# A transformer block on one core: attention groups written out, the maxima turned by TensorE, and two groups in one output bank

## The chip, the core and the metric

The kernel runs on one core of a Trainium2 chip. A core has TensorE (matmuls, written to the banks of PSUM), VectorE, ScalarE, GpSimd and SyncE, which here only issues DMAs. The engines run their own instruction streams in order and wait for each other by semaphores. The metric is the device time of one execution in microseconds; lower is better. The profile comes from one execution that the hardware profiler recorded.

## The reference

The block has two halves on x of 2 x 512 rows of 256. The first is attention with 32 query heads over 8 key heads of 8 columns; the second is a top-1 mixture of 8 experts. The change touches the attention only:

```python
mod = (_silu(c) @ wmod).reshape(2, 6, 1, -1)          # sa, ca, ga, sb, cb, gb
h = _layernorm(x) * (1 + ca) + sa
Q, K, V = heads(h @ Wq.T + bq), heads(h @ Wk.T + bk), heads(h @ Wv.T + bv)
Q, K = _rope(Q, K)                                     # 4 query heads share one K, V head
scores = einsum('bhqd,bhkd->bhqk', Q, K) / sqrt(8)
attn = einsum('bhqk,bhkd->bhqd', softmax(scores), V)
x = x + ga * (attn @ Wo.T + bo)
h = _layernorm(x) * (1 + cb) + sb
x = x + gb * moe_top1(h)                               # gate, dispatch, gelu experts, combine
```

## The kernel before, in words

A *group* is one key head of one batch with its 4 query heads: 16 groups (`NG`), each with 512 tokens, cut into 4 blocks of 128 (`TB`), here called quarters 0 to 3 of a period. K and Q stand split into a high and a low part, 32 rows a head, in `kx` and `qx`, which have four slots, so that one f32r matmul over 64 rows gives exact scores. Two halves of TensorE's rows hold two query heads each.

For each group the kernel makes scores twice. First with queries on the partitions: `max_scores` (L1115) fills one of two bank pairs `max_pair` with two heads, and VectorE's `take_max` (L764) reduces 128x1024 to two negated maxima; there are 8 such pairs a group, two a quarter. Then with keys on the partitions: `exp_scores` (L1127) makes 16 tiles of 128x512 in a ring of three banks, ScalarE's exponential (L630) takes each into `probs`, and `values` (L1135) multiplies V, with a column of ones for the denominators, by them into one output bank. The maxima reach the second scores as two extra rows of `qx`. For this VectorE splits them into two parts (`split_max`, L772 and L774), turns 32x32 blocks (`turn_shift`, L781), and SyncE writes the blocks into `qx` by DMA (`load_shift`, L356), eight DMAs a group, since each turned block of 32 tokens lies on partitions of its own.

At the end of a group ScalarE copies the output bank to `osb` (L638), TensorE transposes it into a bank of a max pair (L1141), and VectorE divides by the denominators (`norm`, L791 and L793). VectorE also copies each group's V into one of four slots `vs` (L785).

The order is written out by hand. In a quarter of period g TensorE issues exponential 0, a maximum pair, exponential 1, a pair, exponential 2, the values of the quarter before, exponential 3. The maxima run 6 quarters ahead of the exponentials: quarters 0 and 1 of period g take the last two quarters of group g+1, quarters 2 and 3 the first two of g+2. The split and turn of g+1 stand at the end of quarter 1. The first exponential of a period waits for `shift_in`. SyncE's queue has, a period: four loads of group g+3, the eight DMAs of g+1, and 1 MB of expert weights. Period 0 and periods 13 to 15 are straight code; 1 to 12 are a hardware loop of three turns of four periods. Before period 0 TensorE makes the first 12 maximum pairs with the second batch's projections between them (`second_batch`); in periods 14 and 15 and behind it works on the first batch's output product, norm and gate (`first_batch`), and the experts follow.

## Time and profile before

| | us |
|---|---|
| median of 3 runs (lowest to highest) | 361.13 (360.64 to 362.47) |
| the profiled execution, its own time | 361.12 |
| its span, first to last instruction | 359.4 |
| TensorE matmul busy | 313.1 |
| VectorE busy | 234.3 |
| ScalarE busy | 169.5 |
| GpSimd busy | 97.5 |

Busy times overlap, as the engines work side by side; matmuls are pipelined, so TensorE's busy share is no measure of how near its peak it is. Where an engine stood, the profile names what ended its wait. An idle engine costs time only where its work is what others wait for.

### The profile page before, as it was taken

How to read it: one execution, taken by the hardware profiler on the slowest of the kernel's cores; microseconds unless marked ns; L12 is line 12 of the kernel's file. 1: busy time of each engine (PE TensorE's matmuls, PEld its weight loads, DVE VectorE, ACT ScalarE, POOL GpSimd, SP SyncE). 2: the span in 40 equal slices, each digit the busy share in tenths (PEclk: the TensorE clock that was granted, in tenths of full speed). 3: DMA queues.
4: the chain of work that ended last, by engine and by line, in shares of the span. 5: the costliest groups of instructions: out<-in, count | busy, mean ns of one | idle time of the engine just before them, and what ended most of it. 6: DMA issues, size and time to landing. Idle time of an engine off the chain costs nothing.

```text
span 359.4 us, 5694 instructions
## 1 busy us (share of the span) xinstructions
PE 313.1 (87%) x1759; PEld 164.8 (46%) x1759; DVE 234.3 (65%) x408; ACT 169.5 (47%) x312; POOL 97.5 (27%) x100
## 2 busy tenths in 40 slices
PE   7799969978894988988898898889998879999991
PEld 4342334323331333333333333334554569999991
DVE  6746886876892767977887797877375732223231
ACT  1014215755672756777677677767561111111110
POOL 6442595639970000000000000000010662232222
PEclk9599995998996989999999999999999899999998
DMA  7618526565339051454245235303030417501100
GB/s 226 224 34 262 130 44 235 147 198 161 92 108 239 10 162 43 121 161 133 40 153 160 64 101 161 118 14 107 3 117 0 166 52 227 177 30 46 35 25 25
DMA packets 27131, 40.88 MB, mean 114 GB/s; under 512 B 5669, under 2 KB 18757, under 8 KB 26986
## 3 DMA queue, kind: packets, MB, share of 16 engines
q1 hardware_dynamic: 24826, 33.70, 30.9%
q0 software_dynamic: 2288, 6.96, 6.4%
q8 instruction: 10, 0.16, 0.2%
q14 instruction: 7, 0.06, 0.1%
HBM read 30.28 MB, written 10.53 MB: 114 GB/s over the span
## 4 chain that ended last, share of the span: by engine, by line
PE 40%; DVE 21%; SPq 19%; DMA 9%; issue 7%; ACT 1%; POOL 1%; DVEq 0%; POOLq 0%; ACTq 0%
SPq L356 18%; DVE sb_negmax L764 13%; DMA sb_qx<-sb_shift_rows 8%; PE max_pair L1377 8%; PE bank L1392 8%; PE bank L1127 5%; PE bank L1135 4%; PE max_pair L1115 2%; PE bank L1039 2%; DMA mod_scratch<-sb_experts 1%; PE max_pair L1010 1%; DVE sb_negparts L772 1%; PE max_pair L1155 1%; PE bank L1338 1%; PE max_pair L1182 1%
## 5 line engine op out<-in xcount | busy, mean ns | idle before, releaser
L764 DVE TENSOR_REDUCE sb_negmax<-max_pair 128x2 f32<-128x1024 f32 x128 | 150.7, 1219 | 43.4 <-PE max_pair L1115 42.7
L630 ACT ACTIVATE sb_probs<-bank 128x512 f32<-128x512 f32 x256 | 137.3, 602 | 68.8 <-PE bank L1127 67.5
L1127 PE MATMUL bank<-sb_qx,sb_kx 64*128 64x512 f32 x256 | 98.5, 478 | 24.3 <-DMA sb_qx<-sb_shift_rows 24.2
L1127 PEld LDWEIGHTS bank<-sb_qx,sb_kx 64*128 64x128 f32 x256 | 41.9, 195 | 97.3 <-ACT sb_probs L630 72.1
L1115 PE MATMUL max_pair<-sb_kx,sb_qx 62*128 62x512 f32 x256 | 66.2, 463 | 4.6 <-DVE sb_attn L793 2.3
L1135 PE MATMUL bank<-sb_probs,sb_vs 128*9 128x512 f32 x512 | 70.1, 621 | 0.0
L522 POOL TENSOR_TENSOR sb_rstd<-sb_rstd,sb_minus_half 128x4 f32<-128x4 f32 x2 | 2.1, 1028 | 172.0 <-DVE sb_rstd L706 172.0
L1115 PEld LDWEIGHTS max_pair<-sb_kx,sb_qx 62*128 62x128 f32 x256 | 30.1, 198 | 23.7 <-DVE sb_negmax L764 12.2
L1377 PE MATMUL max_pair<-sb_attn,sb_experts 128*128 128x128 f32 x256 | 29.8, 276 | 0.6 <-DVE sb_attn L964 0.6
L1377 PEld LDWEIGHTS max_pair<-sb_attn,sb_experts 128*128 128x128 f32 x256 | 29.5, 192 | 1.0 <-issue 0.7
L1392 PE MATMUL bank<-sb_experts,sb_late 128*128 128x256 f32 x128 | 29.0, 380 | 0.0
L668 ACT ACTIVATE sb_late<-max_pair 128x512 f32<-128x512 f32 x16 | 9.6, 597 | 41.1 <-PE max_pair L1377 41.1
L1392 PEld LDWEIGHTS bank<-sb_experts,sb_late 128*128 128x128 f32 x128 | 23.7, 190 | 2.9
L562 POOL DMA_INDIRECT out<-sb_o_sbuf,sb_token_of x8 | 8.1, 1009 | 36.0 <-DVE sb_token_of L969 24.0
L1135 PEld LDWEIGHTS bank<-sb_probs,sb_vs 128*9 128x9 f32 x512 | 7.7, 89 | 21.8 <-ACT sb_probs L630 12.4
L1010 PE MATMUL max_pair<-sb_ident 128*128 128x512 f32 x18 | 13.5, 875 | 3.4 <-DVE sb_rstd L706 1.8
L995 DVE TENSOR_TENSOR sb_o_sbuf<-bank,sb_late 128x256 f32<-128x256 f32 x8 | 3.4, 424 | 18.4 <-PE bank L1392 18.4
L638 ACT COPY sb_o_sbuf<-bank 128x512 f32<-128x512 f32 x16 | 9.4, 588 | 7.1 <-PE bank L1135 6.4
L974 DVE COPY sb_attn<-bank 128x256 f32<-128x256 f32 x7 | 3.0, 425 | 14.2 <-PE bank L1355 14.2
L1039 PE MATMUL bank<-sb_attn,sb_experts 128*128 128x512 f32 (+1 forms) x20 | 10.0, 623 | 0.5 <-ACT sb_attn L579 0.5
L588 ACT ACTIVATE sb_experts<-bank,sb_bkq 128x512 f32<-128x512 f32 (+1 forms) x5 | 3.4, 686 | 14.3 <-PE bank L1039 14.3
L469 POOL TENSOR_TENSOR sb_experts<-sb_experts 64x512 f32<-64x512 f32 (+1 forms) x4 | 5.1, 1275 | 18.5 <-ACT sb_experts L594 10.9
(166 smaller groups left out, 286.6 us busy)
## 6 DMA issues: line engine op xcount, KB each, us to landing
sb_experts<-w_in SPq DMA_DIRECT2D x16, 1024.0 KB, 5.8
sb_qx<-qx_scratch SPq DMA_DIRECT2D x32, 128.0 KB, 4.8
sb_kx<-kx_scratch SPq DMA_DIRECT2D x32, 64.0 KB, 4.7
sb_qx<-sb_shift_rows SPq DMA_DIRECT2D x128, 2.0 KB
qx_scratch<-sb_experts POOLq DMA_DIRECT2D x3, 512.0 KB, 4.4
routed_scratch<-sb_experts POOLq DMA_DIRECT2D x1, 1040.0 KB, 7.2
sb_probs<-routed_scratch SPq DMA_DIRECT2D x8, 130.0 KB, 2.3
sb_x<-x_in SPq DMA_DIRECT2D x2, 512.0 KB, 4.4
```

The lines of the kernel that those rows point to most:

```text
L356: sp.dma_start(rows_h[:, r], shift_rows[from_row:from_row + PARTS * PAIRS * TB, buf, :]).then_inc(shift_in[u], 16)
L630: nc.scalar.activation(probs[:, j % 2, i, :], exp_bank[EXP_RING[G * j + i]][:], ACT.Exp, scale=SCALE).then_inc(exp_done, 1)
L638: nc.scalar.copy(osb[:], o_bank[:]).then_inc(o_saved, 1)
L668: nc.scalar.activation(gelu[:, e % 2, k * FT // 2:(k + 1) * FT // 2, :].rearrange("p f s -> p (f s)"), bank[2 * (e % 2) + k][:], ACT.Gelu_ ...
L764: nc.vector.tensor_reduce(negmax[:, buf, :, i, j], max_pair[turn][:], AX_X, ALU.max, negate=True).then_inc(slot_taken, 1)
L1010: nc.tensor.matmul(bank[to][:, 0:blocks * P].rearrange("p (t q) -> p t q", t=blocks), ident[:], ident[:].unsqueeze(1).to_broadcast([P, blo ...
L1039: last = nc.tensor.matmul(bank[PROJ_BANK[n]][0:r, :], wkqv_sb[:, c, lo:lo + r], hT[:, c, b * T:(b + 1) * T], start=(c == 0), stop=(c == DC ...
L1115: last = nc.tensor.matmul(max_pair[turn][:, h, :], qx[rows_h, slot, i, j * P:(j + 1) * P].bitcast(F32R), kx[rows_h, slot, :].bitcast(F32R) ...
L1127: nc.tensor.matmul(exp_bank[EXP_RING[n]][:], kx[rows_h, slot, j * P:(j + 1) * P].bitcast(F32R), qx[rows_h, slot, i // HALVES, :].bitcast(F ...
L1135: last = nc.tensor.matmul(o_bank[32 * i:32 * i + HD + 1, :], vs[:, slot, j, :], probs[:, j % 2, i, :], start=(j == 0), stop=(j == TB - 1))
L1377: last = nc.tensor.matmul(bank[2 * (e % 2) + k][:, f * P:(f + 1) * P], w1_sb[e][:, c, f0:f0 + P], routedT[:, c, e * CAP:(e + 1) * CAP], st ...
L1392: last = nc.tensor.matmul(bank[4 + e % 2][:, 0:D], gelu[:, e % 2, f, :], w2_sb[e][:, f, :], start=(f == 0), stop=(f == FT - 1))
```

## The change

- The loops over periods are gone on every engine: each period is written out, with slot and tile numbers from two tables (`slot_no_of`, `tile_no_of`) that are built in the order of issue.
- `turn_shift` moves from VectorE to TensorE: a transpose of the 128x32 split maxima into the next tile of the exponential ring, in quarter 1 between the values and exponential 3. ScalarE copies the 32x128 result to `shift_rows` behind exponential 2 of that quarter. For group 0 the turn goes to `last_bank` before the loop.
- `load_shift` is two DMAs of 16 rows of 128 tokens instead of eight of 16 rows of 32.
- The maxima run 7 quarters ahead; `split_max(g+1)` comes behind quarter 0. A quarter's order on TensorE is now: exponential 0, maximum pair, exponentials 1 and 2, values of the quarter before, exponential 3, second maximum pair, its two halves in the other order.
- Two groups share the output bank: the V operand has 18 columns (`WIDE`), nine of them zero, read straight from a padded `vx`, so that an even group adds to columns 0 to 8 and the odd one behind it to 9 to 17. Output copy, transposes and norm come once for two groups, in the next even period. The copies of V to `vs` are gone.
- `vx` is cleared to zero and its ones are set by a second operation; `ga_bo` lies in another buffer; SyncE itself waits for the rows in DRAM where TensorE did; GpSimd waits for the last values before it clears the row slots.

The core of the diff:

```diff
-            def load_shift(buf, u):
-
-                for h in range(HALVES):
-                    rows_h = qx[BASE[h] + SHIFT_ROW:BASE[h] + BROWS, u, :, :].rearrange(
-                        "a i (q r t) -> a r (i q) t", q=TB, r=P // 32)
-                    for r in range(P // 32):
-                        from_row = 32 * r + h * PARTS * PAIRS * TB
-                        sp.dma_start(rows_h[:, r], shift_rows[from_row:from_row + PARTS * PAIRS * TB, buf, :]
-                                     ).then_inc(shift_in[u], 16)
+            def load_shift(g):
+
+                n = PARTS * PAIRS * TB
+                for h in range(HALVES):
+                    sp.dma_start(qx[BASE[h] + SHIFT_ROW:BASE[h] + BROWS, g % SLOTS, :, :].rearrange(
+                        "a i (q t) -> a (i q) t", q=TB), shift_rows[h * n:(h + 1) * n, g % 2, :]
+                        ).then_inc(shift_in[g % SLOTS], 16)
...
+            def save_shift(g):
+
+                act.wait_ge(tile_filled, tile_no_of["shift", g] + 1)
+                if g >= 2:
+                    act.wait_ge(shift_in[(g - 2) % SLOTS], 16 * HALVES * ((g - 2) // SLOTS + 1))
+                nc.scalar.copy(shift_rows[:, g % 2, :],
+                               exp_bank[tile_no_of["shift", g] % 3][0:PARTS * G * TB, 0:P]).then_inc(tile_taken, 1)
...
-            nc.vector.memset(vx[:], 1.0).then_inc(consts, 1)
+            link(nc.vector.memset(vx[:], 0.0))
+            nc.vector.memset(v_cols[:, :, :, HD:HD + 1], 1.0).then_inc(consts, 1)
...
+            def period(g):
+
+                for j in range(TB):
+                    if maxima_of(g, j)[0] < NG:
+                        take_max(*maxima_of(g, j), 0)
+                    if j == 1 and g > 0 and g % 2 == 0:
+                        norm(g // 2 - 1, max_pair[slot_no_of["out", g // 2 - 1] % 2][:, 0, :])
+                    if maxima_of(g, j)[0] < NG:
+                        take_max(*maxima_of(g, j), 1)
+                    if j == 0 and g + 1 < NG:
+                        split_max(g + 1)
...
+            def transpose_max(to):
+
+                return nc.tensor.transpose(to[0:PARTS * G * TB, 0:P],
+                                           negparts[:].rearrange("p h a i j -> p (h a i j)"), ident[:])
+
+            def turn_shift(g):
+
+                n = tile_no_of["shift", g]
+                pe.wait_ge(neg_done, g + 1)
+                pe.wait_ge(tile_taken, n - 2)
+                transpose_max(exp_bank[n % 3]).then_inc(tile_filled, 1)
+
+            def values(g, j):
+
+                pe.wait_ge(tile_taken, exps_taken_to(g, j))
...
+                at = (g * TB + j) * WIDE + (0 if g % 2 else HD + 1)
                 for i in range(G):
-                    last = nc.tensor.matmul(o_bank[32 * i:32 * i + HD + 1, :], vs[:, slot, j, :],
-                                            probs[:, j % 2, i, :], start=(j == 0), stop=(j == TB - 1))
+                    last = nc.tensor.matmul(o_bank[32 * i:32 * i + WIDE, :], vx[:, at:at + WIDE],
+                                            probs[:, j % 2, i, :], start=(j == 0 and g % 2 == 0),
+                                            stop=(j == TB - 1 and g % 2 == 1))
                 last.then_inc(pv_done, 1)
...
                     if j == 0:
-                        pe.wait_ge(shift_in[slot], 16 * SHIFT_DMAS * (it + (1 + v) // 4 + 1))
-                    for_exp(0)
+                        pe.wait_ge(shift_in[g % SLOTS], 16 * HALVES * (g // SLOTS + 1))
+                    if j == 1 and g + 2 < NG:
+                        pe.wait_ge(qk_in[(g + 2) % SLOTS], 32 * HALVES * ((g + 2) // SLOTS + 1))
+                    exp_scores(g, j, 0)
                     for_max(0)
-                    for_exp(1)
+                    exp_scores(g, j, 1)
+                    exp_scores(g, j, 2)
+                    if j > 0:
+                        values(g, j - 1)
+                    elif g > 0:
+                        values(g - 1, TB - 1)
+                    if j == 1 and g > 0 and g % 2 == 0:
+                        n = slot_no_of["out", g // 2 - 1]
+                        pe.wait_ge(o_saved, g // 2)
+                        pe.wait_ge(slot_taken, n - 1)
+                        transpose_o(max_pair[n % 2][:, 0, :]).then_inc(slot_filled, 1)
+                    if j == 1 and g + 1 < NG:
+                        turn_shift(g + 1)
+                    exp_scores(g, j, 3)
                     for_max(1)
...
-            for n in range(PAIRS * TB, PAIRS * TB + TB):
-                max_scores(n, n % PAIRS, 1, n // PAIRS - TB, n % PAIRS)
-                second_batch(n - TB)
+            for n in range(AHEAD):
+                for i in range(PAIRS):
+                    max_scores(1, n, i)
+                    if (n, i) == (0, 0):
+                        pe.wait_ge(neg_done, 1)
+                        transpose_max(last_bank).then_inc(first_turned, 1)
+                    if n < TB // 2:
+                        second_batch(TB + PAIRS * n + i)
```

## Rows read from the trace of the kernel before

**Rows 1.** Page, chain that ended last: lines with their shares of the span.

```profile
SPq L356 18%; DVE sb_negmax L764 13%; DMA sb_qx<-sb_shift_rows 8%; PE max_pair L1377 8%; PE bank L1392 8%; PE bank L1127 5%; PE bank L1135 4%; PE max_pair L1115 2%; PE bank L1039 2%; DMA mod_scratch<-sb_experts 1%; PE max_pair L1010 1%; DVE sb_negparts L772 1%; PE max_pair L1155 1%; PE bank L1338 1%; PE max_pair L1182 1%
```

**Rows 2.** Stretches: length, busy (count) of PE, PEld, DVE, ACT, POOL; clock, DMA, GB/s.

```profile
53.92:67.32 13.40, 12.93 (x56) 5.67 (x57) 10.22 (x12) 8.43 (x16) 8.84 (x8) 0.66 0.49 161
...
141.91:154.38 12.47, 11.20 (x69) 4.33 (x69) 10.40 (x14) 9.00 (x17) 0.00 (x0) 1.00 0.41 117
...
192.06:204.54 12.48, 11.21 (x69) 4.33 (x69) 10.40 (x14) 9.00 (x17) 0.00 (x0) 1.00 0.38 117
...
229.41:241.79 12.38, 11.18 (x68) 4.25 (x68) 10.38 (x14) 8.97 (x17) 0.00 (x0) 1.00 0.28 87
...
241.79:254.89 13.10, 13.00 (x77) 6.05 (x78) 7.07 (x13) 9.07 (x17) 0.00 (x0) 1.00 0.24 81
```

**Rows 3.** Timeline, period 10: start, us, engine, line, work, idle before, what ended it.

```profile
198.14 5.23 SPq L356 DMA_DIRECT2D sb_qx<-sb_shift_rows  x8
...
204.54 0.49 PE L1127 MATMUL bank<-sb_qx,sb_kx 64*128 64x512 f32 x1 [1.06 <-DMA sb_qx<-sb_shift_rows]
```

**Rows 4.** Chain that ended last, in order of time: start, us, what.

```profile
106.99 5.80 DMA sb_qx<-sb_shift_rows
...
140.13 1.66 DMA sb_qx<-sb_shift_rows
...
240.09 1.66 DMA sb_qx<-sb_shift_rows
```

**Rows 5.** Timeline, period 10, TensorE and ScalarE in a plain quarter.

```profile
200.39 0.50 PE L1127 MATMUL bank<-sb_qx,sb_kx 64*128 64x512 f32 x2
...
200.92 2.06 ACT L630 ACTIVATE sb_probs<-bank 128x512 f32<-128x512 f32 x4 [0.80 <-PE bank L1127]
...
201.57 0.50 PE L1127 MATMUL bank<-sb_qx,sb_kx 64*128 64x512 f32 x1
...
202.00 1.04 PE L1135 MATMUL bank<-sb_probs,sb_vs 128*9 128x512 f32 x8
...
202.98 0.50 PE L1127 MATMUL bank<-sb_qx,sb_kx 64*128 64x512 f32 x1
```

**Rows 6.** Timeline, period 10, VectorE: quarters 0 and 1 and what follows them.

```profile
192.82 4.62 DVE L764 TENSOR_REDUCE sb_negmax<-max_pair 128x2 f32<-128x1024 f32 x4 [1.79 <-PE max_pair L1115]
...
197.48 0.17 DVE L772 CAST sb_negparts<-sb_negmax 128x16 fp32r<-128x16 f32 x1
...
197.69 0.17 DVE L774 TENSOR_TENSOR sb_negparts<-sb_negmax,sb_negparts 128x16 f32<-128x16 f32 x1
...
198.03 0.23 DVE L791 RECIPROCAL sb_rden<-max_pair 128x16 f32<-128x16 f32 x1
...
198.40 0.29 DVE L793 TENSOR_TENSOR sb_attn<-max_pair,sb_rden 128x128 f32 x1
```

**Rows 7.** Groups by line: busy us, mean ns, idle before.

```profile
L781 DVE STREAM_TRANSPOSE sb_shift_rows<-sb_negparts 128x32 f32<-128x32 f32 x16 | 3.4, 212 | 0.9
...
L662 ACT COPY sb_attn<-bank 128x128 f32<-128x128 f32 x1 | 0.3, 265 | 6.6 <-PE bank L1338 6.6
```

**Rows 8.** Timeline, period 10: four transposes and the exponential behind them.

```profile
197.31 0.66 PE L1141 MATMUL max_pair<-sb_ident,sb_o_sbuf 128*128 128x128 f32 x4
...
197.90 0.50 PE L1127 MATMUL bank<-sb_qx,sb_kx 64*128 64x512 f32 x1
```

**Rows 9.** Timeline, start of the kernel and the stretch before period 0.

```profile
3.18 0.54 DVE L686 MEMSET sb_vx<- 128x576 f32 x1
...
3.75 1.31 DVE L690 TENSOR_SCALAR sb_c_exp<-sb_c_exp 128x4 f32<-128x4 f32 x1
...
44.67 1.05 DVE L772 CAST sb_negparts<-sb_negmax 128x16 fp32r<-128x16 f32 x1
```

**Rows 10.** Timeline, TensorE in period 0: exponential 2 of two quarters.

```profile
58.16 0.63 PE L1127 MATMUL bank<-sb_qx,sb_kx 64*128 64x512 f32 x1
...
62.02 0.79 PE L1127 MATMUL bank<-sb_qx,sb_kx 64*128 64x512 f32 x1
```

More of the change, by code:

```diff
@@ L396, in _ @@
                          ).then_inc(cols_in, 16)
-            with sp.Fori(0, TURNS) as it:
-                for v in range(SLOTS):
-                    period(it, v)
-            period(TURNS, 0, load=False)
-            period(TURNS, 1, load=False, expert=False)
+            for g in range(1, NG):
+                period(g)
             x1_v = x1_dram.rearrange("(t p) d -> p t d", p=P)
@@ L625, in period, with save_o @@
+            def save_o(pair):
+                act.wait_ge(pv_done, 2 * TB * (pair + 1))
+                nc.scalar.copy(osb[:], o_bank[:]).then_inc(o_saved, 1)
+            for g in range(NG):
                 for j in range(TB):
                     for i in range(G):
-                        act.wait_ge(b_done, 16 * g + 4 * j + i + 1)
-                        if i == 0 and not (v == 3 and isinstance(it, int) and j < 2):
-                            act.wait_ge(pv_done, 4 * g + j - 1)
-                        nc.scalar.activation(probs[:, j % 2, i, :], exp_bank[EXP_RING[G * j + i]][:], ACT.Exp,
-                                             scale=SCALE).then_inc(exp_done, 1)
@@ L632, in period @@
-                        if (j, i) == (0, 2) and not (v == 3 and isinstance(it, int)):
-                            save_o(4 * g)
-            def save_o(steps):
-                act.wait_ge(pv_done, steps)
-                nc.scalar.copy(osb[:], o_bank[:]).then_inc(o_saved, 1)
-            period(-1, 3)
-            with act.Fori(0, TURNS) as it:
-                for v in range(SLOTS):
-                    period(it, v)
-            for v in range(3):
-                period(TURNS, v)
-            save_o(4 * NG)
+                        n = tile_no_of["exp", g, j, i]
@@ L798, in period @@
-            def period(it, v, second=True, third=True):
-                g = 4 * it + 1 + v
-                first = isinstance(it, int) and it == -1
-                for j in range(TB):
-                    ahead, jj, take = 1 + j // 2, (j + 2) % TB, (second, third)[j // 2]
-                    if j == 2 and take:
-                        dve.wait_ge(neg_done, g + 1)
-                    for i in range(PAIRS):
-                        if take:
-                            turn = i if first else (v + (j > 1) + i) % 2
-                            take_max(max_slot(g + ahead, jj, i), turn, (v + 1 + ahead) % 2, jj, i)
-                        if (j, i) == (1, 1) and second:
-                            split_max(g + 1, (v + 2) % 2)
-                            turn_shift(g + 1, (v + 2) % 2, None if first else v, it + 1)
-                        if (j, i) == (1, 1) and second and not first:
-                            norm(g - 1, it, v, max_pair[v % 2][:, 0, :])
-                        if (j, i) == (3, 0) and second:
-                            copy_v(g + 1, (v + 2) % SLOTS)
-                if not second:
-                    norm(g - 1, it, v, bank[0])
@@ L834, in _ @@
+            for n in range(TB + AHEAD):
+                for i in range(PAIRS):
+                    take_max(n // TB, n % TB, i)
+                if n == TB - 1:
+                    split_max(0)
+                if n == TB:
+                    save_v(1)
             dve.wait_ge(rot_copied, 3)
             nc.vector.memset(o_bank[:], 0.0).then_inc(o_clear, 1)
-            period(-1, 3)
-            with dve.Fori(0, TURNS) as it:
-                for v in range(SLOTS):
-                    period(it, v)
@@ L844, in residual @@
+            for g in range(NG - 1):
+                period(g)
             def residual(k, from_banks):
@@ L930, in _ @@
             nc.vector.tensor_copy(attnT[2], bank[1][:]).then_inc(aT_by_dve, 1)
-            period(TURNS, 2, second=False, third=False)
             normalise(0, h2, rstd2_done, h2_norm)
@@ L1118, in max_scores @@
                 last.then_inc(slot_filled, 1)
-            def exp_scores(slot, j, i, before):
-                n = G * j + i
-                back = next(d for d in range(1, G * TB) if EXP_RING[(n - d) % (G * TB)] == EXP_RING[n])
-                if not (isinstance(before, int) and before + n < back):
-                    pe.wait_ge(exp_done, before + n - back + 1)
-                rows_h = slice(BASE[i % HALVES], BASE[i % HALVES] + BROWS)
-                nc.tensor.matmul(exp_bank[EXP_RING[n]][:], kx[rows_h, slot, j * P:(j + 1) * P].bitcast(F32R),
-                                 qx[rows_h, slot, i // HALVES, :].bitcast(F32R),
-                                 start=True, stop=True).then_inc(b_done, 1)
```

292 lines of the change are left out of this document (143 added, 149 removed).

## The prediction

> **What bounds the kernel now.** I read three views in this order: the chain that ended last, the stretches of the attention loop period by period, and then one period of it engine by engine. In the chain, the largest single line is L356 on SyncE's queue with 18%, the issue of the maxima's rows into `sb_qx`; DMA of the same rows has 8% and the maxima L764 have 13% [rows 1]. So a fifth of the time hangs on a transfer of 16 KB a group. I call "period g" the stretch from the first exponential scores of group g to those of g+1. Periods 0 to 13 take 53.92 to 241.79, 187.87 us or 13.4 each; the eight from 141.91 to 241.79 (first and last in [rows 2]) take 12.4 to 12.7 with the full clock, the earlier ones more, with a granted clock of down to 0.66 [rows 2]. No engine fills a period: VectorE is busy 10.4 of 12.48, ScalarE 9.0 [rows 2].
>
> In period 10 the reader sees why. VectorE has the last part of the next group's maxima split and turned at 198.1; SyncE then issues eight DMAs in 5.23 us, the last lands 1.66 us after its issue, and TensorE starts the next period at 204.54 after standing 1.06 us [rows 3, 4]. VectorE stands after that too, for lack of scores. That wait is one limit. The one just behind it is a loop between TensorE and ScalarE, which rows 5 show in an undisturbed quarter: exponential 3 is issued at 200.39, ScalarE takes it from 200.92 for some 0.52 to 0.60 (four in 2.06), its bank comes free, exponential 2 of the next quarter starts at 201.57, the values at 202.00, exponential 3 again at 202.98 [rows 5]. That is 2.59 us a quarter, 10.3 a period, with the clock full and no DMA in it.
>
> **The change, part by part.** *Shift rows.* VectorE's block transpose (0.21, [rows 7]) and eight DMAs go; a TensorE transpose into a tile of the exponential ring, a ScalarE copy of 32x128 and two DMAs come. Issue: 0.65 a DMA [rows 3], so 1.3 instead of 5.2. ScalarE's copy: 0.27, that of 128x128 [rows 7]. Landing: 1.66, at worst 5.80 [rows 4]. The maxima also run a quarter further ahead (7 quarters instead of 6 before period 0), so the split comes at the end of quarter 0 rather than 1. Exponential 3 of quarter 0 stands about 2.25 into a period (a loop of 2.58 less the 0.33 in which a maximum pair goes ahead of the next exponential 0). The turn follows the values one loop later, at 4.8; its output is there at 5.2, copied at 5.5, both DMAs issued at 6.9, landed at 8.5. The next period needs them at 10.6. So the transfer leaves the path with 2.1 us to spare. SyncE's loads of group g+3 (four, ahead of it in the queue) are issued at the period's start and don't reach it; the expert chunk stays behind it. In front of the turn TensorE now waits for the split: VectorE gets the last pair some 0.76 after exponential 3, needs 1.155 for it and 0.42 for the split [rows 6], and is done 2.35 after it, 0.2 before the turn is due. If late, exponential 3 and the second maximum pair queue behind it, and ScalarE behind these.
>
> *What is late next: the loop of 2.58 us.* Its terms stay: three ring banks, values behind exponential 2. The other placing of the maximum pairs costs and gives nothing in it, since they lie where exponential 2 waits for ScalarE. The turn adds to quarter 1 on TensorE. The trace has no transpose of this size; four of 128x128 take 0.59 from the first to the next exponential [rows 8], so one lies between a quarter, 0.15, and 0.59. I take 0.30, since much of a short run is its change of layout. Odd periods: 4 x 2.58 + 0.30 = 10.62.
>
> *Two groups in one output bank.* Output copy and transposes come every second period. In an even period the transposes now stand between values and exponential 3, inside the loop: about 0.50 of the 0.59 [rows 8]. The norm is double: reciprocal 0.23 and two products of 0.29 [rows 6], 0.9 with gaps. TensorE's first maximum pair of quarter 2 needs that bank, and exponentials 1 and 2 queue behind it: some 0.33 late. Even periods: 10.32 + 0.30 + 0.50 + 0.33 = 11.45. Values keep their price: 18 columns out instead of 9, the same 512 streamed. Copies of V go from VectorE.
>
> VectorE is then behind the loop: 8 maxima at 1.155 (four in 4.62), 0.42 for the split, 0.45 for half a norm make 10.1 a period [rows 6]. ScalarE has 16 x 0.52 + 0.27 + 0.3, about 8.9. Both are under 11.0.
>
> *Before the loop.* VectorE's clear of `vx` doubles (0.54 more) and gets a second small part; the next operation, 1.31 us for four elements, looks like a wait for GpSimd, so that I expect 0, with 0.7 as the bound [rows 9]. TensorE now stands for the first split, which its CAST of 1.05 makes late (45.9; [rows 9]), then turns. Queued behind are the second batch's rotations; GpSimd, which uses them, is still on an earlier tile. Then it does two more maximum pairs than before. The shift rows would be in by 50 to 51, earlier than period 0 starts now, but VectorE's maxima last to about 55, and the first period can start at 53.2 (51 to 54). I put period 0 at 10.9; if the clock falls again, as in the 0.66 of period 0 before, 13.4 [rows 2].
>
> *Written out.* Same instructions without loop registers, on every engine; I take 0, since the straight part of the code, periods 13 to 15, has no dearer form of the same work: period 13 takes 12.38, the last looped ones 12.4 to 12.7 [rows 2]. GpSimd now waits for the last values before it clears two row slots, where it waited for the last copy of V; it has other work until then, 0. Either sign is possible, within 0.3 a period.
>
> *Behind the loop.* From 241.79 to the span's end, 359.4, are 117.6. Period 14 is no longer on the DMA but on TensorE with the first batch's pieces [rows 2]; period 15 loses its transposes and a norm, the last norm gets a second product: together -0.2.
>
> **Sum**, in the profiled execution: start 53.2, period 0 10.9, seven odd periods 74.3, six even ones 68.7, one late landing as in rows 4 (4.1 late less 2.1 to spare, half of the time) 1.0, the rest 117.4: a span of 325.5. Around the span lie 361.12 - 359.4 = 1.7; 361.12 is also the median (361.13). **327 us.**
>
> **Two rules of the Trainium skill.** Rows 7 and 8: VectorE turned the maxima in 0.21, TensorE and ScalarE will need some 0.57. "VectorE: DVE Perf Modes", section "Rules for kernel authors", holds that VectorE is fastest for 32x32 blocks. By that alone 16 groups would lose 5.8 us; the row agrees on the size, but the blocks cost eight DMAs, and rows 3 decide for me. Rows 5: from exponential 2 to values lie 0.43, where two exponentials of one layout start within 0.50 together. "TensorEngine Tiling (Array Packing)", section "Key Properties", says that a change of tiling mode drains TensorE; the trace agrees. By it the turn would pay on both sides, an estimate of 0.43 more in each of 14 periods, 333 us.
>
> **Rivals.** (a) *VectorE becomes the bound*: if the pairs' new place lets the loop run under 2.5 us, periods are 10.1 to 10.2: 53.2 + 10.8 + 13 x 10.2 + 117.4 + 1.7 = 316. For it: VectorE's four maxima without a gap; against: the loop's 2.59 has no maximum in its terms [rows 5, 6]. (b) *In-order waits add up*: each maximum pair, turn and transpose stands before an exponential; at 0.7 a period more, 11.7, the time is 53.5 + 11.5 + 152 + 1 + 117.4 + 1.7 = 337. For it: three engines busy over 80% with one pair of buffers. A turn dearer than 0.30 belongs here. (c) *The transfer stays last*: if landings take 5.8 each time [rows 4], not 1.66, 2.0 a period come back: 353. Against: the nine landings of the chain from 140.13 to 240.09 took 1.66 or 1.67 [rows 4]. (d) *Slower than before: the low clock*. For most of period 0 the granted clock (0.66 on the whole, [rows 2]) stood at the lower of its levels, 1.2 GHz, and exponential 2 came every 3.86 us (58.16 to 62.02, [rows 10]). With the turns and transposes at double, a period would be 16.5, and the time 403. It is slower than before from the point where 44% of the loop runs at that level ((13.4 - 11.0)/(16.5 - 11.0)). For it: the loop still has short stands in every quarter. Against: eight periods with stands of 0.9 to 1.2 kept 2.4 GHz [rows 2]. (e) *No gain*: the rows come no earlier since the turn itself waits: about 360.
>
> **Chances.** Forecast (322 to 332) 0.52, (a) 0.14, (b) 0.22, (c) 0.06, (d) 0.03, (e) 0.03. The range must reach into (a) and (b): 315 to 341. What a measurement can tell from no change is about 0.5%: faster 0.94, same 0.03, slower 0.03.
>
> **What would show it.** Right: no stand of TensorE for `sb_shift_rows` in later periods; two DMAs of 0.6 after each turn; odd periods of about 10.6 and even ones of 11.4; exponential 2 every 2.6 us in plain quarters; granted clock 1.00 in the loop. The turn is mis-sized if values to exponential 3 in an odd quarter 1 is not near 1.3. The norm's term is wrong if even and odd periods are alike. Wrong altogether: TensorE standing long for `sb_negparts` before a turn, VectorE without gaps, or a low clock in the loop.

## The result, and the profile after

| | before | after |
|---|---|---|
| median, us (lowest to highest, executions) | 361.80 (360.64 to 364.82, 4) | 329.13 (327.20 to 331.55, 4) |
| profiled execution: its time, its span | 361.12, 359.4 | 327.2, 325.5 |
| time after / time before, 95% interval | | 0.909 (0.900 to 0.917) |

The kernel became faster by 9%, and the forecast was 327 us (315 to 341). The profiled execution is the fastest of the four. Some executions of a kernel take over 1.5% longer than its fastest; the ratios leave these out, the medians here and below do not, and without them six of the medians below would be 0.6 to 2.7 us lower, which changes no comparison. The profile after answers the rows of before as follows. The chain that ended last, by engine and by line (page, as [rows 1]):

```profile
PE 73%; DVE 21%; issue 2%; ACT 2%; POOL 1%; POOLq 0%; DVEq 0%; ACTq 0%
PE bank L1142 16%; PE bank L1116 15%; DVE sb_negmax L775 12%; PE max_pair L1105 9%; PE max_pair L1367 9%; PE bank L1382 8%; PE bank L1028 2%; DVE sb_negparts L787 1%; PE max_pair L1190 1%; PE max_pair L1163 1%; PE bank L1328 1%; DVE sb_probs L721 1%; PE bank L1036 1%; DVE sb_attn L801 1%; PE max_pair L999 1%
```

SyncE's 18% and the DMA's 8% of [rows 1] are gone; the values (L1142) and the exponential scores (L1116) stand in their place. Three stretches, with the columns of [rows 2]: period 0, period 9 (odd), period 10 (even).

```profile
51.50:64.23 12.73, 11.79 (x60) 4.50 (x57) 11.31 (x12) 8.32 (x16) 8.22 (x8) 0.73 0.60 203
152.62:163.22 10.60, 10.54 (x69) 3.74 (x65) 9.81 (x11) 8.56 (x17) 0.00 (x0) 1.00 0.44 136
163.22:174.44 11.22, 11.11 (x71) 4.25 (x69) 10.42 (x14) 9.11 (x18) 0.00 (x0) 1.00 0.45 136
```

Period 10 took 12.48 before and takes 11.22. How the shift now travels is seen in the timeline of period 9 (start, us, engine, line, work, idle before it):

```profile
152.62 0.40 PE L1116 MATMUL bank<-sb_qx,sb_kx 64*128 64x512 f32 x1
...
156.48 1.05 PE L1142 MATMUL bank<-sb_probs,sb_vx 128*18 128x512 f32 x8
...
157.11 0.17 DVE L789 TENSOR_TENSOR sb_negparts<-sb_negmax,sb_negparts 128x16 f32<-128x16 f32 x1
...
157.47 0.28 PE L1122 MATMUL bank<-sb_ident,sb_negparts 128*32 128x128 f32 x1
157.68 0.49 PE L1116 MATMUL bank<-sb_qx,sb_kx 64*128 64x512 f32 x1
...
157.79 0.25 ACT L634 COPY sb_shift_rows<-bank 32x128 f32<-32x128 f32 x1 [0.32 <-PE bank L1122]
...
158.07 1.27 SPq L360 DMA_DIRECT2D sb_qx<-sb_shift_rows  x2
...
159.29 1.05 PE L1142 MATMUL bank<-sb_probs,sb_vx 128*18 128x512 f32 x8
...
163.22 0.40 PE L1116 MATMUL bank<-sb_qx,sb_kx 64*128 64x512 f32 x1
```

The split ends at 157.28, the turn starts at 157.47, 4.85 into the period; SyncE is done with its two DMAs at 159.34, and the next period starts at 163.22 with no wait for them, where [rows 3] showed a stand of 1.06. Between the turn and exponential 3 lie 0.21. An even period has the four transposes there as well:

```profile
144.66 0.58 ACT L640 COPY sb_o_sbuf<-bank 128x512 f32<-128x512 f32 x1
...
145.39 1.05 PE L1142 MATMUL bank<-sb_probs,sb_vx 128*18 128x512 f32 x8
...
146.37 0.66 PE L1149 MATMUL max_pair<-sb_ident,sb_o_sbuf 128*128 128x128 f32 x4
...
146.87 0.27 PE L1122 MATMUL bank<-sb_ident,sb_negparts 128*32 128x128 f32 x1
...
147.07 0.49 PE L1116 MATMUL bank<-sb_qx,sb_kx 64*128 64x512 f32 x1
...
147.49 0.49 DVE L801 TENSOR_TENSOR sb_attn<-max_pair,sb_rden 128x128 f32<-128x128 f32 x2
...
148.03 0.50 PE L1105 MATMUL max_pair<-sb_kx,sb_qx 62*128 62x512 f32 x2
...
148.69 1.05 PE L1142 MATMUL bank<-sb_probs,sb_vx 128*18 128x512 f32 x8
```

Values start every 2.59 to 2.60 us in a plain quarter, as in [rows 5]; the quarter with the turn takes 2.81 (156.48 to 159.29), that with transposes and turn 3.30 (145.39 to 148.69), and the one in which ScalarE copies the output bank (144.66) 2.74 (142.65 to 145.39).

### The profile page after: what moved, and what is told of

Read it like the earlier page. It is cut to its first block, busy times and chain, and to the rows that moved or that the text cites. A ratio compares the mean times of both kernels' runs of the same rounds, so it can differ in the third digit from the quotient of the medians.

```text
span 325.5 us, 4736 instructions
## 1 busy us (share of the span) xinstructions
PE 301.9 (93%) x1743; PEld 156.2 (48%) x1743; DVE 229.0 (70%) x369; ACT 166.6 (51%) x320; POOL 97.9 (30%) x100
## 4 chain that ended last, share of the span: by engine, by line
PE 73%; DVE 21%; issue 2%; ACT 2%; POOL 1%; POOLq 0%; DVEq 0%; ACTq 0%
PE bank L1142 16%; PE bank L1116 15%; DVE sb_negmax L775 12%; PE max_pair L1105 9%; PE max_pair L1367 9%; PE bank L1382 8%; PE bank L1028 2%; DVE sb_negparts L787 1%; PE max_pair L1190 1%; PE max_pair L1163 1%; PE bank L1328 1%; DVE sb_probs L721 1%; PE bank L1036 1%; DVE sb_attn L801 1%; PE max_pair L999 1%
## 5 line engine op out<-in xcount | busy, mean ns | idle before, releaser
L649 ACT ACTIVATE sb_probs<-bank 128x512 f32<-128x512 f32 x256 | 135.1, 602 | 34.8 <-PE bank L1116 33.8
L1116 PE MATMUL bank<-sb_qx,sb_kx 64*128 64x512 f32 x256 | 91.5, 450 | 0.7 <-ACT sb_probs L649 0.7
L1105 PE MATMUL max_pair<-sb_kx,sb_qx 62*128 62x512 f32 x256 | 70.6, 480 | 3.3 <-DVE sb_negmax L775 2.5
L1116 PEld LDWEIGHTS bank<-sb_qx,sb_kx 64*128 64x128 f32 x256 | 42.0, 188 | 59.6 <-ACT sb_probs L649 54.8
L1142 PE MATMUL bank<-sb_probs,sb_vx 128*18 128x512 f32 x512 | 68.3, 605 | 0.5
L1142 PEld LDWEIGHTS bank<-sb_probs,sb_vx 128*18 128x18 f32 x512 | 8.8, 96 | 18.0 <-ACT sb_probs L649 9.1
L999 PE MATMUL max_pair<-sb_ident 128*128 128x512 f32 x18 | 12.1, 797 | 3.4 <-DVE sb_rstd L716 1.8
L556 POOL DMA_INDIRECT sb_vx<-x_scratch,sb_token_of x8 | 8.2, 1022 | 6.0 <-DVE sb_token_of L958 3.8
```

Of the source, the lines that this page charges most:

```text
L556: pool.indirect_dma_start(x1_slots[:, e % 2, :], None, x1_dram[:, :], bass.IndirectOffsetOnAxis(ap=token_of[:, e:e + 1], axis=0), bounds_c ...
L649: nc.scalar.activation(probs[:, j % 2, i, :], exp_bank[n % 3][:], ACT.Exp, scale=SCALE).then_inc(tile_taken, 1)
L999: nc.tensor.matmul(bank[to][:, 0:blocks * P].rearrange("p (t q) -> p t q", t=blocks), ident[:], ident[:].unsqueeze(1).to_broadcast([P, blo ...
L1105: last = nc.tensor.matmul(max_pair[n % 2][:, h, :], qx[rows_h, g % SLOTS, i, j * P:(j + 1) * P].bitcast(F32R), kx[rows_h, g % SLOTS, :].bi ...
L1116: nc.tensor.matmul(exp_bank[n % 3][:], kx[rows_h, g % SLOTS, j * P:(j + 1) * P].bitcast(F32R), qx[rows_h, g % SLOTS, i // HALVES, :].bitca ...
L1142: last = nc.tensor.matmul(o_bank[32 * i:32 * i + WIDE, :], vx[:, at:at + WIDE], probs[:, j % 2, i, :], start=(j == 0 and g % 2 == 0), stop ...
```

## The experiments

The question is what sets the 2.60 us. My theory is the loop of the prediction: ScalarE reads exponential 3, its bank comes free, exponential 2 of the next quarter goes into it, the values follow, then exponential 3. I call it the ring. Period 9 of after shows it (PEld is a weight load of TensorE):

```profile
154.87 0.50 PE L1116 MATMUL bank<-sb_qx,sb_kx 64*128 64x512 f32 x1
...
154.87 0.73 PE L1105 MATMUL max_pair<-sb_kx,sb_qx 62*128 62x512 f32 x2
...
155.41 2.06 ACT L649 ACTIVATE sb_probs<-bank 128x512 f32<-128x512 f32 x4 [0.54 <-PE bank L1116]
...
156.05 0.18 PEld L1116 LDWEIGHTS bank<-sb_qx,sb_kx 64*128 64x128 f32 x1 [0.31 <-ACT sb_probs L649]
```

Exponential 3 starts at 154.87, together with the second pair. ScalarE has stood 0.54 for it and reads it from 155.41. Exponential 2 of the next quarter waits for ScalarE until 156.05, the values start at 156.48 (above), and the next product behind them 0.98 later. Rivals: VectorE's maxima; TensorE's own amount of work (it is shown busy for 10.54 of 10.60); the transfer. The table gives the time of each kernel and one measure that start and end of the kernel don't disturb: ten periods, from the turn in period 3 to the turn in period 13, read from each timeline.

| kernel | median us (executions: 4) | ten periods, us |
|---|---|---|
| the change | 329.13 | 109.15 |
| half of the keys in VectorE's maxima | 322.58 | 109.07 |
| half of the keys in the maxima's scores too | 324.73 | 109.03 |
| half of the exponentials | 322.47 | 105.24 |
| values in bfloat16 | 312.86 | 98.71 |
| eight DMAs a group | 344.98 | 116.81 |
| four DMAs a group | 329.15 | 109.13 |
| second maximum pair early | 331.24 | 109.62 |
| transposes twice | 333.09 | 111.24 |
| transposes and turn behind exponential 3 | 333.16 | 111.67 |
| values in two halves | 342.09 | 115.90 |
| both of these | 339.22 | 114.75 |
| values in two halves, pair early | 338.76 | 114.46 |

**Half of the keys in VectorE's maxima.**

```
- nc.vector.tensor_reduce(negmax[:, g % 2, :, i, j], max_pair[n % 2][:], AX_X, ALU.max,
+ nc.vector.tensor_reduce(negmax[:, g % 2, :, i, j], max_pair[n % 2][:, :, 0:T // 2], AX_X, ALU.max,
```

> Left out: VectorE takes the maximum of each pair over the first half of the keys alone (the subtracted value need not be the true maximum, so the probabilities keep their meaning); nothing else changes. Theory, the ring of three exponential banks between TensorE and ScalarE bounds a quarter (2.60 us): VectorE stands 0.2 to 0.25 us a quarter now, so shorter maxima only lengthen that; no change, 329 us, within 2 us. Rival, VectorE bounds the loop: its two maxima of some 1.2 us a quarter fall to about half, and the quarter goes to the next limit, ScalarE's four exponentials of 2.06 us: up to 0.5 us a quarter, 60 quarters, 30 us, about 300 us. Rival, TensorE's own work bounds: no change here either.

**And half of the scores for them.**

```
- last = nc.tensor.matmul(max_pair[n % 2][:, h, :],
+ last = nc.tensor.matmul(max_pair[n % 2][:, h, 0:T // 2],
...
-                         kx[rows_h, g % SLOTS, :].bitcast(F32R), start=True, stop=True)
+                         kx[rows_h, g % SLOTS, 0:T // 2].bitcast(F32R), start=True, stop=True)
```

> Left out: TensorE computes the scores for the maxima over the first half of the keys, and VectorE takes the maximum over that half alone. It relieves both engines of half their work on maxima. Theory of the ring: the maximum pairs lie beside the ring's loop, so no change, 329 us, within 2 us. Rival, TensorE's own work bounds (it is shown busy for 43.6 of 44 us in the loop): two of the four score products of a quarter that serve the maxima, some 0.4 us, fall away in each of 60 quarters: some 20 us less, about 309 us. Rival, VectorE bounds: as in the run that halves the reductions alone, about 300 us.

The ten periods took 109.07 and 109.03 us against 109.15: the loop did not notice. The stretch from 116 to 160 us, columns as in [rows 2]; first the change, then the kernel with half the reductions, then the one with half the scores as well:

```profile
116.00:160.00 44.00, 43.62 (x276) 15.98 (x268) 40.79 (x47) 35.67 (x72) 0.00 (x0) 1.00 0.44 134
```

```profile
116.00:160.00 44.00, 43.46 (x276) 16.85 (x268) 23.83 (x47) 35.60 (x72) 0.00 (x0) 1.00 0.43 135
```

```profile
116.00:160.00 44.00, 40.20 (x274) 16.89 (x275) 23.58 (x46) 35.22 (x71) 0.00 (x0) 1.00 0.43 137
```

VectorE is busy for 23.8 of 44 us where the change has it at 40.8, and TensorE for 40.2 instead of 43.6, at the same pace. So neither bounds the loop, although TensorE looked full. The total was 6.5 and 4.4 us shorter all the same, more than the 2 us that I had allowed. In the profiled run with half reductions the values of group 0 start 2.8 us earlier (53.42 instead of 56.24) and groups 0 to 3 take 43.1 instead of 45.5: before and at the start of the loop VectorE's maxima do count. That execution (325.40 us; the profiled one of the change took 327.20) lost 3.4 of these 5.2 us again, 2.5 of them behind the loop. With half of the scores as well they start at 52.49. In the eleven kernels with full maxima they start between 56.2 and 58.8, so the direction is sure and the size is not.

**Half of the exponentials.**

```
- nc.scalar.activation(probs[:, j % 2, i, :], exp_bank[n % 3][:], ACT.Exp,
+ cols = T if g == 0 else T // 2
+ nc.scalar.activation(probs[:, j % 2, i, 0:cols], exp_bank[n % 3][:, 0:cols], ACT.Exp,
```

> Left out: from the second group on ScalarE takes the exponential of half of the columns only (the other half of the probabilities is stale). Theory of the ring: the exponential lies in the loop, a quarter shortens until VectorE's two maxima bound it (2.3 to 2.5 us instead of 2.60): 11 us less, about 318 us, and VectorE stands no more for the maximum scores. Rival, TensorE's own work bounds: no change, 329 us. Rival, VectorE bounds already: no change, 329 us.

ScalarE was no more than 81% busy (35.7 of 44 us), and relieving it is what helped: plain quarters of 2.38 to 2.46, ten periods in 105.24.

```profile
116.00:160.00 44.00, 43.10 (x286) 15.61 (x284) 42.11 (x48) 24.19 (x75) 0.00 (x0) 1.00 0.45 141
```

VectorE is now busy for 42.1 of 44 us; 2.36 for its two maxima is the next limit, as expected. Whoever reads busy shares would have taken TensorE's amount of work for the limit and passed over ScalarE, which stood a fifth of the time and was part of it. The gain, 6.7 us, is six tenths of the 11 that I had expected; the quarters with turn and transposes even became longer (2.87 and 3.52 instead of 2.81 and 3.30).

**Values in bfloat16.**

```
- probs = pbuf[:].rearrange("p (a i t) -> p a i t", a=2, i=G)
+ probs = pbuf[:].bitcast(BF16)[:, 0:2 * G * T].rearrange("p (a i t) -> p a i t", a=2, i=G)
...
- v_cols = vx[:, HD + 1:].rearrange("p (g k c) -> p g k c", g=NG, k=TB)
+ vb = vx[:].bitcast(BF16)[:, 0:NG * TB * WIDE + HD + 1]
+ v_cols = vb[:, HD + 1:].rearrange("p (g k c) -> p g k c", g=NG, k=TB)
...
- last = nc.tensor.matmul(o_bank[32 * i:32 * i + WIDE, :], vx[:, at:at + WIDE],
+ last = nc.tensor.matmul(o_bank[32 * i:32 * i + WIDE, :], vb[:, at:at + WIDE],
```

> Changed: the probabilities and the values are bfloat16 instead of float32 in the product that sums the values (lower precision, the same work otherwise); that product of 0.98 us a quarter should take about a quarter of it. Theory of the ring: the product lies in the loop between exponential tile 2 and 3 of a quarter, and the quarter falls from 2.60 us to what VectorE's maxima allow, 2.3 to 2.5 us: 6 to 14 us less, 315 to 323 us. Rival, VectorE bounds already: no change, 329 us. Rival, TensorE's own work bounds: the whole 0.7 us a quarter would come off until VectorE takes over, so the same 315 to 323 us; the runs without half of the maxima and of the exponentials tell that one apart.

```profile
132.46 0.39 PE L1143 MATMUL bank<-sb_probs,sb_vx 128*18 128x512 bf16 x4
...
132.78 0.50 PE L1117 MATMUL bank<-sb_qx,sb_kx 64*128 64x512 f32 x1
```

From the values to exponential 3 lie 0.32 instead of 0.98, and a plain quarter takes 2.25 to 2.27. Ten periods lost 10.4 us, and the total fell to 312.9, below what I had expected. VectorE is busy for 43.6 of 44 us, so its maxima bind here. It is a different computation, with less precision in the sums.

**Eight DMAs again, or four.** Only the transfers are cut up; turn, banks and order stay. With r = 4, and the waits for four times as many (r = 2 for four DMAs):

```
+ for r in range(4):
+     sp.dma_start(rows_h[:, r], shift_rows[h * n:(h + 1) * n, g % 2, P // 4 * r:P // 4 * (r + 1)]
+                  ).then_inc(shift_in[g % SLOTS], 16)
```

> Changed: each of the two transfers of a group's shift is cut into four by columns, so that SyncE issues eight again as in the kernel before; all else stays. Theory, the gain of the change came from the issue of these transfers leaving the path: turn 4.85 us into a period, copied at 5.4, eight issues of 0.64 us end at 10.5, landed 1.6 to 1.7 later at 12.2, needed at 10.7 (odd) or 11.1 (even): TensorE stands 1.1 to 1.5 us at the start of each period, 14 periods: 15 to 21 us more, 344 to 350 us, and a stand of TensorE for a DMA is back in the trace. Rival, the gain came from the maxima turned by TensorE and the fewer transposes alone: no change, 329 us, and no such stand.

> Changed: each of the two transfers of a group's shift is cut into two, four issues a group. Theory: issued by 5.4 + 2.6 = 8.0 us into the period, landed by 9.7, needed at 10.7 to 11.1; 1 us is left, so no change, 329 us within 2 us, no stand of TensorE for a DMA. Rival, the transfer has less spare than that (issues behind other transfers of SyncE, landings of up to 5.8 us as one in the kernel before): stands return in some periods, 331 to 337 us.

With eight, 16 us came back, and the chain names SyncE again (19%, and the DMA 8%). Its timeline, period 9:

```profile
158.45 5.19 SPq L363 DMA_DIRECT2D sb_qx<-sb_shift_rows  x8
...
164.73 0.49 PE L1118 MATMUL bank<-sb_qx,sb_kx 64*128 64x512 f32 x1 [0.75 <-DMA sb_qx<-sb_shift_rows]
```

So half of the 32 us were in the issue of those eight transfers alone, even though the turn now comes a quarter earlier. A stand is 0.75, not the 1.1 to 1.5 that I gave: I counted the landing from the end of the last issue, and it runs from its start (the chain of this run has it as below, and the eighth issue began at about 163.0). 

```profile
163.03 1.66 DMA sb_qx<-sb_shift_rows
```

The total still came out as expected, because period 0 starts 3.6 us later (55.14 instead of 51.50), and periods 1 and 2 paid more (14.9 and 12.3 us from values to values, 10.8 and 11.3 in the change). With four, the time is that of the change, with a single stand of 0.30, at the start of period 2.

**Second maximum pair early.** The pair, its place in VectorE's order and in the table of slots go back to where they were (the norm of an even period comes behind the pair).

```
  exp_scores(g, j, 1)
+ for_max(1)
  exp_scores(g, j, 2)
...
  exp_scores(g, j, 3)
- for_max(1)
```

> Undone: the second maximum pair of a quarter stands between exponential tile 1 and 2 again, ahead of the values; the turn, the banks and the transfers stay as in the changed kernel. Theory as on record: where the pair stands costs and gives nothing, since TensorE waits for ScalarE ahead of exponential 2 anyway; 329 us within 2 us, plain quarters of 2.60 us. Rival, in-order waits: the pair needs a bank that VectorE frees only after 1.2 us a pair, so exponential 2 and the values queue behind that wait; 0.1 to 0.4 us a quarter, 60 quarters, 335 to 353 us, and plain quarters of 2.7 to 3.0 us.

Plain quarters of 2.59 to 2.60, turns 10.57 to 10.59 and 11.21 to 11.23 apart but for one distance of 11.86 whose cause I don't know, 331.24 us (327.07 to 332.97). This part of the change neither gains nor costs; the ratio to before is 0.908 (0.897 to 0.919), that of the change 0.909.

**Transposes twice.**

```
- for q in range(TB):
+ for q in 2 * list(range(TB)):
```

> Doubled: the four transposes of an output bank are made twice (the second writes the same). Theory: behind the values of a quarter they lie in the ring's loop at their full price; the second quarter of the seven even periods goes from 3.30 to 3.79 us: 3.4 us more in all, 331 to 334 us. Rival, they lie beside other work: no change of that quarter. Rival, norm's reading of the bank is what is priced (0.33 us as predicted): the quarter grows by less than the four transposes' 0.49 us.

```profile
147.69 1.05 PE L1142 MATMUL bank<-sb_probs,sb_vx 128*18 128x512 f32 x8
...
148.68 1.09 PE L1149 MATMUL max_pair<-sb_ident,sb_o_sbuf 128*128 128x128 f32 x8
...
149.61 0.27 PE L1122 MATMUL bank<-sb_ident,sb_negparts 128*32 128x128 f32 x1
...
151.42 1.05 PE L1142 MATMUL bank<-sb_probs,sb_vx 128*18 128x512 f32 x8
```

The quarter went from 3.30 to 3.73. Four more transposes are 0.43 (0.93 for eight, 0.50 for four), and all of it is paid. The norm behind them starts 0.43 later, and the next pair now stands 0.20 for it (150.74), but the quarter grows by no more than the transposes.

**Moved, not removed: transposes and turn behind exponential 3.** If the loop lies between exponentials 2 and 3, work behind 3 should be free.

```
- TURN_AT = (1, 2)
+ TURN_AT = (1, 3)
...
  values(g, j - 1)                 # or of the group before
+ exp_scores(g, j, 3)
+ turn_shift(g + 1)                # j == 1
  transpose_o(...)                 # j == 1 of an even period
- turn_shift(g + 1)
- exp_scores(g, j, 3)
  for_max(1)
```

> Moved: turn and the four transposes of an output bank stand behind exponential tile 3 of the second quarter, ahead of the second maximum pair, and ScalarE copies the turned shift one exponential later; the values stay whole. Theory of the ring: both leave the loop; the second quarter goes from 2.81 (odd) and 3.30 (even) to about 2.60 to 2.75: 15 x 0.2 and 7 x 0.45 us, 4 to 6 us less, 323 to 325 us; the shift lands 0.5 us later, within its spare. Rival, they are priced wherever they stand, since TensorE works without a break: no change, 329 us.

It was not free: 333.16 us. The odd quarter went from 2.81 to 2.76, the even one from 3.30 to 3.77. The even one in the timeline:

```profile
149.41 1.05 PE L1142 MATMUL bank<-sb_probs,sb_vx 128*18 128x512 f32 x8
...
150.39 0.49 PE L1116 MATMUL bank<-sb_qx,sb_kx 64*128 64x512 f32 x1
...
150.82 0.28 PE L1122 MATMUL bank<-sb_ident,sb_negparts 128*32 128x128 f32 x1
...
150.94 0.60 PE L1149 MATMUL max_pair<-sb_ident,sb_o_sbuf 128*128 128x128 f32 x4
...
151.47 0.50 PE L1105 MATMUL max_pair<-sb_kx,sb_qx 62*128 62x512 f32 x2
...
151.81 0.40 PE L1116 MATMUL bank<-sb_qx,sb_kx 64*128 64x512 f32 x1
...
152.24 0.60 ACT L649 ACTIVATE sb_probs<-bank 128x512 f32<-128x512 f32 x1 [0.59 <-PE bank L1116]
...
152.51 0.50 PE L1105 MATMUL max_pair<-sb_kx,sb_qx 62*128 62x512 f32 x2 [0.31 <-DVE sb_attn L801]
...
152.85 0.40 PE L1116 MATMUL bank<-sb_qx,sb_kx 64*128 64x512 f32 x2
...
153.18 1.05 PE L1142 MATMUL bank<-sb_probs,sb_vx 128*18 128x512 f32 x8
```

ScalarE now stands 0.59 for exponential 0, which is queued behind the turn, the transposes and the second pair; and the next pair stands 0.31 for the norm, which holds its bank. From this I concluded that the ring has not one loop but four, one through each gap between two consecutive tiles, and that the widest gap decides. No run shows that, and the rows say something simpler: from values to values TensorE's products follow each other without a wait for ScalarE, 3.77 in all with the 0.31 for the norm. Exponential 3, which in the change starts together with the second pair, now stands alone ahead of the turn and takes 0.43 (150.39 to 150.82). In this quarter, as in the odd one, TensorE's own work is the limit, as the rival had it, though its 329 us left the lost overlap out.

**Values in two halves.** Each half has 256 of the 512 columns; one stays ahead of exponential 3, one goes behind it. In the second kernel the turn and the transposes follow behind the second half, as above.

```
+ cols = slice(part * T // 2, (part + 1) * T // 2)
- last = nc.tensor.matmul(o_bank[32 * i:32 * i + WIDE, :], vx[:, at:at + WIDE],
-                         probs[:, j % 2, i, :], start=(j == 0 and g % 2 == 0),
+ last = nc.tensor.matmul(o_bank[32 * i:32 * i + WIDE, cols], vx[:, at:at + WIDE],
+                         probs[:, j % 2, i, cols], start=(j == 0 and g % 2 == 0 and part == 0),
...
- values(g, j - 1)
+ values(g, j - 1, 0)
...
  exp_scores(g, j, 3)
+ values(g, j - 1, 1)
  for_max(1)
```

> Changed: the product that sums the values is cut into two halves of its columns; the first half stays ahead of exponential tile 3, the second goes behind it (same work and precision). Theory of the ring: the loop from ScalarE's last exponential over tile 2 and the values to tile 3 loses half of the values' 0.98 us, so the plain quarter falls from 2.60 to VectorE's 2.3 to 2.4 us (2.38 in the run with half of the exponentials, 2.25 in the one with bfloat16 values): 0.2 to 0.35 us by 57 quarters, 11 to 20 us less, 309 to 318 us. Rival, TensorE's own work: two products of 256 columns cost more than one of 512 and TensorE has nothing to spare, so the quarter stays or grows: 329 to 335 us.

> Both edits together: the values in two halves of their columns around exponential tile 3, then turn and transposes, then the second maximum pair. Theory: the gains add as long as VectorE's maxima (two of 1.13 to 1.2 us a quarter) leave room: plain quarters 2.3 to 2.4 us, second quarters not above 2.8: 15 to 24 us less than the changed kernel, 305 to 314 us. Rival, VectorE is then the bound and takes the second edit's gain away, since the pair behind turn and transposes comes later to it: the time of the split alone. Rival, TensorE's own work: 323 us or more.

Both were slower than the change, 342.09 and 339.22 us, with plain quarters of 2.66 to 2.69. My theory had no term for it, so I rewrote it (the four gaps) and tried the order in which no gap holds more than one half or one pair: the halves as above, the second pair between exponentials 1 and 2.

> Changed: the values in two halves of their columns, the first ahead of exponential tile 3 and the second behind it, and the second maximum pair between tiles 1 and 2, so that no two consecutive tiles have more than one half of the values or one pair between them. Theory, rewritten after the runs that only moved work: with three banks a tile waits for ScalarE to have read the one three before it, so a quarter is 1.62 us plus the longest work of TensorE between any two consecutive tiles (0.98 for the whole values: 2.60; half of them and a pair, 0.9: 2.5 to 2.7). Here the longest is 0.56, which would give 2.2; TensorE's own work, six products of 0.21 and 1.11 for the values, 2.4 us, and VectorE's two maxima, 2.36 us, then bound it: plain quarters of 2.4 to 2.5 us, and 316 to 323 us. Rival, the split in itself is what made that run slower (shorter products keep ScalarE waiting wherever they stand): quarters of 2.66 us and 335 to 345 us.

338.76 us, quarters of 2.66 to 2.72: the rewritten theory missed too, and the rival held. What the split costs stands in the timeline of the first of these kernels, one quarter of TensorE:

```profile
153.51 0.63 PE L1143 MATMUL bank<-sb_probs,sb_vx 128*18 128x256 f32 x8
154.07 0.49 PE L1116 MATMUL bank<-sb_qx,sb_kx 64*128 64x512 f32 x1
154.49 0.63 PE L1143 MATMUL bank<-sb_probs,sb_vx 128*18 128x256 f32 x8
155.05 0.51 PE L1105 MATMUL max_pair<-sb_kx,sb_qx 62*128 62x512 f32 x2
...
156.19 0.63 PE L1143 MATMUL bank<-sb_probs,sb_vx 128*18 128x256 f32 x8
```

A half takes 0.56, so two take 1.12 instead of 0.98. Exponential 3, alone between the halves, takes 0.42; in the change it runs beside the second pair, which starts with it (both at 154.87 in period 9). The other five products take 1.14. That is 2.68 with TensorE never waiting, while ScalarE and VectorE stand 0.63 and 0.32 for it: here its own work is the bound. I take this from the rows; no run took the lost overlap away by itself. In the last kernel the weight loads of the second pairs wait for VectorE as well, some 0.2 a quarter, but the five products still take 1.12 to 1.19. A version that beats the change at its precision was not found.

## Why the prediction was right, step by step

- **The limit of before** was the issue of eight DMAs: shown by the run with eight DMAs, which lost 16 us of the gain with nothing else undone. No run takes the other half apart. In the profiled executions it lies mostly in periods 0 to 5: they take 88.0 us before, 74.3 with eight DMAs and 68.0 after; periods 6 to 13 take 99.9, 93.4 and 87.3. In the first six the granted clock was 0.87 before, 0.94 and 0.95 in the other two. Whether the greater lead of the maxima, the one output bank for two groups, the written-out loops or the clock made that part is open. **That the transfer leaves the path with 2.1 us to spare** held too: twice the DMAs cost nothing in the steady loop, four times cost 0.75 a period. The step by which I reached it counted landing from the wrong end, and was 0.6 too careful.
- **The loop of 2.58** is 2.60, and the half exponentials and the shorter values show that it is a loop through ScalarE; the two kernels with half maxima show that it is not VectorE and not TensorE's amount of work, at this order of the products. Rival (a) is right as the next limit: VectorE's two maxima of some 2.3 us a quarter, which the shorter values reached.
- **The turn** at 0.30 was too dear: 0.21, all of it in the loop (2.81 against 2.60), with ScalarE's copy of 0.25 hidden. From values to exponential 3 lie 1.20 (156.48 to 157.68), where I had set 1.3 as the sign. Odd periods: 10.62 forecast, 10.60 measured. By the Trainium skill, "TensorEngine Tiling (Array Packing)", section "Key Properties", a change of tiling mode drains TensorE. The trace fits it from an exponential that runs alone to the values or to the turn (0.42 to 0.43), but not the estimate of 0.43 more for the turn that I drew from it: behind values, a turn costs 0.21 in all. By the Trainium skill, "VectorE: DVE Perf Modes", section "Rules for kernel authors", VectorE is fastest for 32x32 transposes. The rows agree: 0.21 [rows 7] against 0.57 for turn and copy, as estimated (157.47 to 158.04). The loss of 5.8 us that I worked out from it did not come, since only 0.21 of the 0.57 is on the path, and six DMAs are gone.
- **The transposes** at 0.50 held: 0.50, and 0.43 for four more.
- **The norm's 0.33 was the step that failed.** The quarter's 3.30 is 2.60 with transposes and turn on top, and nothing else. The overlap was wrong: the norm ends at 147.98 and the pair behind it starts at 148.03, in time for the ring. With doubled transposes the pair stood 0.20 for the norm, still hidden. It appeared, at 0.31, only where the transposes were put behind exponential 3. The sign that I had named, even and odd periods alike, can't tell: transposes and output copy keep them apart without the norm. In its place stands a smaller term that I had not seen: the copy of the output bank takes ScalarE 0.58, and the quarter that holds it has 2.74 instead of 2.60 (read from the trace, not tried by itself). Even periods: 11.45 forecast, 11.22 measured.
- **The place of the second maximum pair** costs and gives nothing: shown.
- **The sum** is right to 0.1 us partly by luck: errors of 1 to 2 us cancel, and they are those of the fastest of four executions; the median lies 2 us above. Period 0 starts at 51.50 instead of 53.2 (-1.7). It takes 12.73 instead of 10.9 (+1.8), with a granted clock of 0.73 against 0.66 before; I had named that case, at 13.4, but not taken it. Periods 1 to 13 take 142.6 instead of 144.0 (-1.4). The rest takes 118.6 instead of 117.4 (+1.2); 0.6 of that lies in period 14, where the values of groups 14 and 15 are 14.96 apart, 14.33 before. The 1 us for a late landing belonged to something else: in period 3 the turn stood 0.80 for the split (below). That the loops are written out was not tried by itself, nor one group in an output bank; that neither has a large effect of its own is argued from the terms of the sum, not shown.
- **The clear of `vx`** took 1.03 instead of 0.54; the step of 1.31 behind it [rows 9] shrank to 0.45, and the next one starts at 5.08 instead of 5.09: 0 as forecast.

Period 0 and the late split in the timeline of after:

```profile
56.24 1.91 PE L1142 MATMUL bank<-sb_probs,sb_vx 128*18 128x512 f32 x8
...
60.31 1.05 PE L1142 MATMUL bank<-sb_probs,sb_vx 128*18 128x512 f32 x8
...
90.40 2.65 POOL L503 TENSOR_TENSOR sb_wo_ga<-sb_experts,sb_mod_rows 128x512 f32<-128x512 f32 x2
90.54 1.17 DVE L787 CAST sb_negparts<-sb_negmax 128x16 fp32r<-128x16 f32 x1
...
91.97 0.28 PE L1122 MATMUL bank<-sb_ident,sb_negparts 128*32 128x128 f32 x1 [0.80 <-DVE sb_negparts L789]
```

The first values take 1.91 instead of 1.05, at the lower clock (granted 0.50 from 56.24 to 58.15, which is 1.2 GHz), and their quarter 4.07.

## What to carry to other kernels

Count a small transfer by its number of DMAs first: here two instead of eight, 0.65 us of issue each, were half of the gain, at a price of a transpose (0.21 a period) and a copy that was hidden. Where tiles go round a ring of banks, look for the loop: here 1.62 for the trip through ScalarE and back to the values, plus what TensorE does between exponential 2 and 3 (0.98: 2.60; 1.68: 3.30; 2.12: 3.73). Judge it by leaving half of an engine's work out, not by busy shares. And before splitting a product to shorten a gap, look at what stood beside it: a split can cost more in lost overlap than the gap gives.

## What the runs showed of the hardware that I had not expected

- Products of 64 and of 62 rows run side by side (a pair starts within 0.01 us of an exponential), while values or a turn behind an exponential that runs alone start only 0.42 to 0.43 after it (0.33 where two exponentials start together, at 152.85 above). Exponential 3 is nearly free next to a pair and costs 0.42 between two products of the values, 0.43 between values and turn.
- A CAST of 128x16 on VectorE took 0.17 to 0.18 us in most periods, and 1.17 (period 3) and 0.93 (period 0) while GpSimd worked. The first split, ahead of period 0, took 1.02, and 1.05 in the kernel before [rows 9].
- Time before the loop scatters: the values of group 0 start between 56.2 and 57.5 us in six kernels that are alike up to there (the change, half of the exponentials, transposes twice, transposes and turn behind exponential 3, values in two halves, both of these). An effect of 1 or 2 us is better read from periods than from totals.
